# First layer of a two-layer graph kernel: ScalarE scales the five own rows, VectorE adds them, TensorE sums only the spilled chunks

## The chip, the core and the metric

The kernel runs on one core of a Trainium2 chip. Its engines are TensorE (PE, with PEld for the loading of weights), VectorE (DVE), ScalarE (ACT), GpSimd (POOL) and SyncE (SP); they run side by side and meet only at semaphores. The metric is the time of one execution in device microseconds, as the median of several.

## The reference, cut to what matters

There are 8192 rows `x` of 128 numbers and an adjacency of 8192 x 8192 int32, of which about one entry in a thousand is one, so some eight per row. Two layers follow each other; each normalises, takes a softmax over the neighbours of a row and adds a weighted sum of the neighbours' features:

```
h = relu(layernorm(x));  x = x + L0(h, adj, Wq, Wk)
h = relu(layernorm(x));  x = x + L1(h, adj, W, b_W, a_vec, b_a)

L0: att = softmax(where(adj > 0, cos(h Wk^T, h Wq^T), -9e15));   prop = att @ h
    rows without neighbours keep h;   result = 0.5 * prop + 0.5 * h
L1: e = leaky_relu(g @ a1 + g @ a2 + b_a) with g = h W^T + b_W;  result = softmax(where(adj > 0, e, -9e15)) @ g
```

The change lies in `att @ h` of L0.

## The kernel before, in words

**Tiles and lists.** The 8192 rows are 64 tiles of 128 rows, one row on each partition (`T = 64`). The kernel turns the dense adjacency into lists of neighbours. A row's first five neighbours are its *own* slots (`K = 5`). What a row has beyond five goes into *spilled* chunks of 128 edges, shared by eight tiles (`QT = 8`, 27 chunks for eight tiles): three or four new chunks come with each tile, and `SPAN` says which of them a tile can touch (four to six).

**The adjacency stream.** SyncE loads the adjacency (268 MB) in pieces of 1 MB, four to a tile, into a ring of six (`RING = 6`). TensorE folds each piece into keys (`folds`, L1000), after which the piece's place is free for the next load. VectorE takes the largest keys out (`extract`, L1372 to L1381), decodes them (`decode`) and sorts them into neighbour indices (`compact`, L1418 to L1440). All this is done several tiles ahead of their use: eight tiles at first, and then fewer (`LAGS`), in the last quarter four, where decode and compact of a pair of tiles lie in the same iteration (`soon`); before, compact comes one iteration after decode.

**The loop of the first layer.** Each engine has its own order written out, one iteration per tile:

- *TensorE:* half of the folds of a tile ahead, `weighted(t-4)`, small matmuls of the second layer's preparation, the other folds, and the matmuls that spread the owner rows over the edges of the spilled chunks (`owners`, L1025). Before the folds or after `weighted` come the offsets of the spilled edges (L1008, L1010), which need VectorE's `compact`.
- *ScalarE:* copies of the owner rows (`copy_owners`, L1172), the scores, one per slot, as a scaled sum over a product (L1190), their exponentials, three passes that make the owner masks (L1158 to L1162), and `diags`: five instructions that scale the identity matrix by the five weights of each row (L1209).
- *VectorE:* the weight matrices of the spilled chunks (`spill_weights`, L1491), the products of the own slots (L1474) and, once the gathers of the spilled chunks have landed, of the shared slots (L1481), the index selection for the next shared gathers (`select`, L1454 to L1463), `offsets`, `compact`, `extract`, `finish(t-5)` (L1497, L1498) and `decode`.
- *GpSimd:* for each tile five indirect gathers of own rows from `tab0` into `G` (L938) and three or four of shared rows into `Gc` (L946). The table's rows have 130 numbers (`ROW`): 128 features, a norm and a one. The own gathers of tile t wait until `weighted(t-5)` has read the buffer (`s_pv`; five buffers, `GR = 5`), the shared ones until the indices are written (`s_idx`).

**The weighted sum.** TensorE adds everything into one PSUM tile: for each spilled chunk its weight matrix times the gathered rows (L1037), and for each own slot the diagonal matrix of weights times the gathered rows (L1039; L1053 for the last tile, in two parts). The column of ones gives the sum of the weights. `finish` takes the reciprocal of that column and adds the scaled sum to the result:

```
nc.tensor.matmul(pv_ps[p][:, 0:ROW], diag[t % DR][:, s, :], G[q][:, s, :], start=False, stop=s == K - 1)   # L1039
link(nc.vector.reciprocal(den[p][:, :], pv_ps[p][:, ONE:ONE + 1]))                                          # L1497
nc.vector.scalar_tensor_tensor(out=res[:, t, :], in0=pv_ps[p][:, 0:D], scalar=den[p][:, :], in1=res[:, t, :], ...)
```

Waits written with `link` let VectorE go on only when its own instruction has ended. After each pair of tiles `finish` also starts the second layer's normalisation (`vector_var`).

**The second layer** (`lists_*`, L509 to L658) gathers again by the same lists, from `tab1`, and uses the tiles `diag` in the same way (L561, L594).

Of the kernel before, what the change touches and what calls it, by code (L numbers as in the profile page):

```python
# [46 lines left out]
def adjacency_layers(nc, x, adj, wq, wk, w, b_w, a_vec, b_a, out):  # L47
# [40 lines left out]
    GR, CR, HR, DR = 5, 20, 8, 3  # L88
# [22 lines left out]
    with ctx:  # L111
# [58 lines left out]
        diag = [sb(f"diag{p}", [P, K, D]) for p in range(DR)]  # L170
# [252 lines left out]
        s_dg, s_W, s_pv, s_fin = sem("l0_diag"), sem("l0_spill_weights"), sem("l0_weighted"), sem("l0_finished")  # L423
# [102 lines left out]
        def lists_tensor(pe):  # L526
# [25 lines left out]
            def weighted(t):  # L552
# [5 lines left out]
                for s in range(K + n):  # L558
                    lhs = diag[p][:, s, :] if s < K else WT[p][:, s - K, :]
# [12 lines left out]
        def lists_scalar(act):  # L572
# [12 lines left out]
            def own_weights(t):  # L585
# [7 lines left out]
                for s in range(K):  # L593
                    last = nc.scalar.activation(diag[p][:, s, :], ident[:, :], ACT.Copy, scale=sc[p][:, s:s + 1])  # L594
# [313 lines left out]
        with nc.Block() as block:  # L908
# [10 lines left out]
            def _(pool):  # L919
# [43 lines left out]
            def _(pe):  # L963
# [65 lines left out]
                def weighted(t):  # L1029
                    p, q, n = t % 2, t % GR, PAIRED[t % QT]  # L1030
# [12 lines left out]
                def weighted_last(t):  # L1043
                    p, q, n = t % 2, t % GR, PAIRED[t % QT]
                    pe.wait_ge(s_W, paired(t + 1))
                    pe.wait_ge(s_fin, t - 1)
                    for j in range(n):
                        v, s, e = shared(t, SPAN[t % QT][0] + j)
                        nc.tensor.matmul(pv_ps[p][:, 0:ROW], W[p][j], Gc[:, e, :], start=j == 0, stop=False)
                    for part, (a, b) in enumerate(((0, 3), (3, K))):  # L1050
# [66 lines left out]
            def _(act):  # L1117
# [511 lines left out]
```

## Time and profile before

| | us |
|---|---|
| median of 3 runs | 1575.17 (1573.13 to 1579.38) |
| the profiled execution | 1583.12 |
| its span, first to last instruction | 1581.1 |
| mean granted TensorE clock | 0.858 of full speed |

| engine | busy us | share of the span |
|---|---|---|
| PE | 1111.4 | 70% |
| PEld | 897.8 | 57% |
| POOL | 1078.0 | 68% |
| DVE | 1004.1 | 64% |
| ACT | 970.7 | 61% |

The shares are means over two layers with different limits. In the page's 40 slices of 39.5 us the DMA engines are busy at nine tenths or more through the first twenty and at two to three tenths from the 23rd on; the GB/s fall from about 390 to 60 at the same place. The first layer thus ends at about 895 us, the adjacency stream at about 811. The rows further down are read by stretch: one before 608 us, where the lists are made five tiles or more ahead, one from 608 to 811 us, where they are made four ahead, and the run out after 811 us. A bracket at the end of a timeline row is the time that the engine stood idle in front of it and what ended that.

### The profile page before, as it was taken

The numbers are of one execution on the slowest core, as the hardware profiler recorded it, in microseconds if no ns is written. First come the engines' busy times: TensorE is split into PE (matmuls) and PEld (weight loads), VectorE is DVE, ScalarE is ACT, GpSimd is POOL, SyncE is SP. The second block draws the span as 40 slices with busy tenths as digits, with TensorE's granted clock in tenths as the row PEclk, the third lists the DMA queues.
The fourth block names the chain that finished last, engine by engine and source line by source line (L and its number), as shares of the span: only waits on it lengthen the run. The fifth ranks groups of instructions, "written<-read, shape, count | busy, mean of one in ns | idle before, by whom it ended". The sixth has DMA issues, their size and how long they took to land.

```text
span 1581.1 us, 23122 instructions
## 1 busy us (share of the span) xinstructions
PE 1111.4 (70%) x6529; PEld 897.8 (57%) x6529; DVE 1004.1 (64%) x4123; ACT 970.7 (61%) x2795; POOL 1078.0 (68%) x1121
## 2 busy tenths in 40 slices
PE   6987778888769877878777456566556655565566
PEld 4664555565556655556556345565555655565455
DVE  6985698879786888777886334443444344434444
ACT  5653877788678678777778755444544454445433
POOL 2246777677666767666676377777777777777774
PEclk9997898989998999999897678788878778878888
DMA  9999999999999999999962122222222222222222
GB/s 360 420 364 395 379 398 399 401 363 399 392 396 333 398 395 381 387 398 398 394 220 53 45 58 60 60 61 60 61 59 60 61 60 60 60 61 60 61 58 46
DMA packets 90477, 358.52 MB, mean 227 GB/s; under 512 B 23653, under 2 KB 36328, under 8 KB 57576
## 3 DMA queue, kind: packets, MB, share of 16 engines
q1 hardware_dynamic: 49128, 277.05, 44.2%
q0 software_dynamic: 34304, 71.42, 18.0%
q10 hardware_dynamic: 6912, 8.52, 1.5%
q8 instruction: 54, 0.88, 0.2%
q14 instruction: 79, 0.65, 0.1%
HBM read 344.18 MB, written 12.72 MB: 226 GB/s over the span
## 4 chain that ended last, share of the span: by engine, by line
POOL 48%; issue 18%; DMA 16%; PE 10%; ACT 4%; DVE 3%; SPq 0%; ACTq 0%; POOLq 0%; DVEq 0%
POOL arena L521 19%; DMA arena<-in_adj_dram 14%; POOL arena L516 13%; POOL arena L938 10%; POOL arena L946 7%; PE ps L1000 3%; DMA arena<-tab,idx_shared 2%; PE ps L981 1%; PE ps L1025 1%; ACT prod L1190 1%; PE ps L1037 1%; PE ps L561 1%; PE ps L987 1%; PE ps L1010 0%; PE ps L1039 0%
## 5 line engine op out<-in xcount | busy, mean ns | idle before, releaser
L938 POOL DMA_INDIRECT arena<-tab,idx_own x320 | 327.0, 1022 | 116.7 <-issue 94.2
L521 POOL DMA_INDIRECT arena<-tab,idx_own x320 | 302.1, 944 | 97.5 <-issue 97.5
L537 PE MATMUL ps<-ident,arena 128*128 128x128 f32 x736 | 155.3, 388 | 281.1 <-DMA arena<-tab,idx_shared 281.1
L1000 PE MATMUL ps<-arena,fold 128*128 128x512 fp8e4 x1024 | 284.2, 417 | 72.7 <-DMA arena<-in_adj_dram 72.4
L537 PEld LDWEIGHTS ps<-ident,arena 128*128 128x128 f32 x736 | 137.6, 284 | 296.5 <-DMA arena<-tab,idx_shared 296.5
L946 POOL DMA_INDIRECT arena<-tab,idx_shared x216 | 204.7, 948 | 108.1 <-issue 54.9
L516 POOL DMA_INDIRECT arena<-tab,idx_shared x216 | 205.5, 951 | 86.6 <-issue 65.5
L1000 PEld LDWEIGHTS ps<-arena,fold 128*128 128x128 bf16 x1024 | 93.4, 101 | 218.2 <-DMA arena<-in_adj_dram 103.4
L581 ACT COPY arena<-ps 128x512 f32<-128x512 f32 (+1 forms) x120 | 52.9, 490 | 256.7 <-PE ps L548 249.9
L1190 ACT ACTIVATE prod<-prod,arena 128x128 f32<-128x128 f32 x528 | 203.4, 390 | 0.0
L644 DVE SCALAR_TENSOR_TENSOR arena<-ps,s_all,arena 128x512 f32<-128x512 f32 (+1 forms) x120 | 70.1, 624 | 194.1 <-PE ps L537 192.2
L1025 PE MATMUL ps<-arena,R 128*128 128x154 f32 x736 | 132.0, 337 | 51.2 <-ACT R L1162 51.2
L1025 PEld LDWEIGHTS ps<-arena,R 128*128 128x128 f32 x736 | 124.2, 224 | 68.6 <-ACT R L1162 54.5
L1172 ACT COPY arena<-ps 128x308 f32<-128x308 f32 (+1 forms) x88 | 39.9, 456 | 140.7 <-PE ps L1025 133.7
L561 PE MATMUL ps<-arena,diag 128*128 128x130 f32 x640 | 123.9, 364 | 2.0 <-issue 2.0
L561 PEld LDWEIGHTS ps<-arena,diag 128*128 128x128 f32 x640 | 120.2, 282 | 2.4 <-issue 2.4
L649 DVE TENSOR_SCALAR arena<-arena,s_all 128x5 f32<-128x5 f32 x64 | 14.7, 230 | 167.7 <-DMA arena<-tab,idx_own 167.7
L588 ACT ACTIVATE arena<-arena,negm 128x773 f32<-128x773 f32 (+1 forms) x64 | 58.5, 914 | 97.1 <-DVE negm L654 97.1
L561 PE MATMUL ps<-arena 128*128 128x130 f32 x736 | 103.3, 294 | 0.0
L594 ACT ACTIVATE diag<-ident,arena 128x128 f32<-128x128 f32 x320 | 100.4, 389 | 2.1
L561 PEld LDWEIGHTS ps<-arena 128*128 128x128 f32 x736 | 100.8, 215 | 0.0
L1481 DVE TENSOR_TENSOR prod<-arena 128x384 f32<-128x384 f32 (+3 forms) x72 | 39.6, 559 | 96.4 <-DMA arena<-tab,idx_shared 96.3
(197 smaller groups left out, 2511.7 us busy)
## 6 DMA issues: line engine op xcount, KB each, us to landing
arena<-in_adj_dram SPq DMA_DIRECT2D x256, 1024.0 KB, 14.5
arena<-tab,idx_own POOLq DMA_INDIRECT x640, 3.1
arena<-tab,idx_shared POOLq DMA_INDIRECT x432, 2.6
tab<-arena ACTq DMA_DIRECT2D x16, 260.0 KB, 7.5
tab<-tw ACTq DMA_DIRECT2D x32, 130.0 KB
res<-in_x_dram SPq DMA_DIRECT2D x8, 512.0 KB, 12.0
out_dram<-arena SPq DMA_DIRECT2D x64, 64.0 KB, 1.6
prod<-in_L_gnn_Wq_dram SPq DMA_DIRECT2D x1, 64.0 KB
```

The costliest lines, as they stand in the source:

```text
L516: pool.indirect_dma_start(out=GS[:, (C * h + c) % CR1, :], out_offset=None, in_=tab1, in_offset=bass.IndirectOffsetOnAxis(ap=idx_shared[:, ...
L521: pool.indirect_dma_start(out=GO[q][:, s, :], out_offset=None, in_=tab1, in_offset=bass.IndirectOffsetOnAxis(ap=idx_own[:, t, s:s + 1], ax ...
L537: last = nc.tensor.matmul(T_ps[c // 4][:, c % 4 * P:(c % 4 + 1) * P], GS[:, (C * h + first + c) % CR1, D:D + 1].to_broadcast([P, P]), iden ...
L561: last = nc.tensor.matmul(out_ps[p][:, 0:ROW], lhs, rhs, start=s == 0, stop=s == K + n - 1)
L588: nc.scalar.activation(sc[p][:, 0:K + n * P], sc[p][:, 0:K + n * P], ACT.Exp, bias=negm[:, p:p + 1]).then_inc(s_ex1, 1)
L594: last = nc.scalar.activation(diag[p][:, s, :], ident[:, :], ACT.Copy, scale=sc[p][:, s:s + 1])
L644: last = nc.vector.scalar_tensor_tensor(out=sc[p][:, a:a + w], in0=T_ps[b][:, 0:w], scalar=s1, in1=m[:, 4 * b * P:4 * b * P + w], op0=ALU. ...
L938: pool.indirect_dma_start(out=G[t % GR][:, s, :], out_offset=None, in_=tab0, in_offset=bass.IndirectOffsetOnAxis(ap=idx_own[:, t, s:s + 1] ...
L946: pool.indirect_dma_start(out=Gc[:, (C * (t // QT) + c) % CR, :], out_offset=None, in_=tab0, in_offset=bass.IndirectOffsetOnAxis(ap=idx_sh ...
L1000: last = nc.tensor.matmul(keys_ps[t % 2], fold[:, PIECE_BITS * f + b, :], ring8[m % RING][:, b * WORDS:(b + 1) * WORDS], start=False, stop ...
L1025: last = nc.tensor.matmul(E_ps[g % 2][:, k * REC:(k + 1) * REC], R[w % 2][:, at * P:(at + 1) * P], owner[:, w, :], start=w == of[0], stop= ...
L1190: last = nc.scalar.activation(prod[p][:, s, :], prod[p][:, s, :], ACT.Copy, scale=norm_of, accum_out=score[p][:, s:s + 1])
```

## The change

ScalarE's five instructions scale the gathered own rows instead of the identity and write `scaled`, [128, 5, 130], of which there are two (`diag` had three). VectorE adds the five in one reduction, `own_sum(t-3)`, into `own_of`, and `finish` adds the PSUM tile to it before the reciprocal. TensorE's `weighted` keeps only the matmuls of the spilled chunks; `weighted_last` goes. `G` is free when it has been scaled, so the own gathers wait for `s_dg` and the shared gathers take over the wait for `s_pv`. The second layer keeps its diagonal matrices, in the first 128 columns of `scaled`.

```
-    GR, CR, HR, DR = 5, 20, 8, 3
+    GR, CR, HR, DR = 5, 20, 8, 2
-        diag = [sb(f"diag{p}", [P, K, D]) for p in range(DR)]
+        scaled = [sb(f"scaled{p}", [P, K, ROW]) for p in range(DR)]
+        own_of = [sb(f"own_of{p}", [P, ROW]) for p in range(2)]
...
                 def gather_own(t, first, end, landed):
                     pool.wait_ge(s_own, t // 2 + 1)
+                    if t >= GR:
+                        pool.wait_ge(s_dg, t - GR + 1)
...
                 for t in range(T - 1):
+                    gather_own(t, 0, K, s_g[0][t % GR])
                     if t >= GR:
                         pool.wait_ge(s_pv, t - GR + 1)
-                    gather_own(t, 0, K, s_g[0][t % GR])
                     gather_shared(t)
...
                 def weighted(t):
                     pe.wait_ge(s_W, paired(t + 1))
-                    pe.wait_ge(s_dg, t + 1)
                     if t >= 2:
                         pe.wait_ge(s_fin, t - 1)
                     for j in range(n):
                         v, s, e = shared(t, SPAN[t % QT][0] + j)
-                        nc.tensor.matmul(pv_ps[p][:, 0:ROW], W[p][j], Gc[:, e, :], start=j == 0, stop=False)
-                    for s in range(K):
-                        last = nc.tensor.matmul(pv_ps[p][:, 0:ROW], diag[t % DR][:, s, :], G[q][:, s, :], start=False,
-                                                stop=s == K - 1)
-                    last.then_inc(s_pv, 1)
...
+                        last = nc.tensor.matmul(pv_ps[p][:, 0:ROW], W[p][j], Gc[:, e, :], start=j == 0, stop=j == n - 1)
                     last.then_inc(s_pv, 1)
...
-                def diags(t):
+                def scale_own(t):
                     act.wait_ge(s_ex, t + 1)
                     if t >= DR:
-                        act.wait_ge(s_pv, t - DR + 1)
+                        act.wait_ge(s_sum, t - DR + 1)
                     for s in range(K):
-                        last = nc.scalar.activation(diag[t % DR][:, s, :], ident[:, :], ACT.Copy, scale=weight[t % 4][:, s:s + 1])
+                        last = nc.scalar.activation(scaled[t % DR][:, s, :], G[t % GR][:, s, :], ACT.Copy,
+                                                    scale=weight[t % 4][:, s:s + 1])
                     last.then_inc(s_dg, 1)
...
+                def own_sum(t):
+                    dve.wait_ge(s_dg, t + 1 + t // (T - 1))
+                    if t >= 2:
+                        dve.wait_ge(s_fin, t - 1)
+                    nc.vector.tensor_reduce(own_of[t % 2][:, :], scaled[t % DR][:, :, :].rearrange("p s c -> p c s"), AX.X,
+                                            ALU.add).then_inc(s_sum, 1)
+
                 def finish(t):
                     p = t % 2
+                    dve.wait_ge(s_sum, t + 1)
                     dve.wait_ge(s_pv, t + 1)
-                    link(nc.vector.reciprocal(den[p][:, :], pv_ps[p][:, ONE:ONE + 1]))
-                    nc.vector.scalar_tensor_tensor(out=res[:, t, :], in0=pv_ps[p][:, 0:D], scalar=den[p][:, :],
+                    link(nc.vector.tensor_tensor(own_of[p][:, :], own_of[p][:, :], pv_ps[p][:, 0:ROW], ALU.add))
+                    link(nc.vector.reciprocal(den[p][:, :], own_of[p][:, ONE:ONE + 1]))
+                    nc.vector.scalar_tensor_tensor(out=res[:, t, :], in0=own_of[p][:, 0:D], scalar=den[p][:, :],
...
                     if t >= 5:
                         finish(t - 5)
+                    if t >= 3:
+                        own_sum(t - 3)
                     if t in decoded:
                         decode(decoded[t])
...
                 finish(T - 5)
+                own_sum(T - 3)
...
                 finish(T - 4)
+                own_sum(T - 2)
...
                 finish(T - 2)
+                own_sum(T - 1)
                 second.vector_stats(dve, link, PAIRS - 2)
                 finish(T - 1)
```

## Rows read from the trace of the kernel before

**Rows 1.** Busy time by stretch: stretch, its us, engines busy (instructions), clock, DMA share, GB/s.

```profile
207.00:592.00 385.00, 311.74 (x1836) 222.54 (x1835) 315.34 (x1522) 292.47 (x1003) 272.74 (x275) 0.92 1.00 387
...
608.00:811.00 203.00, 166.56 (x974) 119.39 (x973) 166.36 (x803) 155.56 (x535) 139.83 (x144) 0.91 1.00 388
811.00:895.00 84.00, 56.54 (x347) 51.83 (x345) 55.04 (x269) 64.93 (x239) 45.81 (x45) 0.78 0.23 52
```

**Rows 2.** Waits from 207 to 592 us: who, for whom, us in total, times, longest.

```profile
PE ps L1000 <- DMA arena<-in_adj_dram: 49.8, 37, 2.8
...
DVE prod L1481 <- DMA arena<-tab,idx_shared: 39.8, 25, 6.0
DVE sel L1454 <- ACT arena L1172: 10.2, 10, 2.3
DVE Wc L1491 <- PE ps L1039: 2.9, 2, 2.2
DVE sel L1454 <- ACT arena L1174: 2.9, 1, 2.9
...
POOL arena L938 <- PE ps L1039: 15.7, 10, 5.2
```

**Rows 3.** Waits from 608 to 811 us.

```profile
DVE prod L1481 <- DMA arena<-tab,idx_shared: 31.2, 11, 4.1
POOL arena L946 <- DVE idx_shared L1463: 23.2, 12, 3.8
...
PE ps L1000 <- DMA arena<-in_adj_dram: 2.9, 2, 1.9
```

**Rows 4.** Timeline of VectorE: start us, us, line, operation; the shared products of four tiles.

```profile
666.31 0.56 DVE L1481 TENSOR_TENSOR prod<-arena 128x384 f32<-128x384 f32 x1
...
676.83 0.56 DVE L1481 TENSOR_TENSOR prod<-arena 128x384 f32<-128x384 f32 x1 [3.00 <-DMA arena<-tab,idx_shared]
...
690.32 0.62 DVE L1481 TENSOR_TENSOR prod<-arena 128x128 f32<-128x128 f32 x2
...
702.09 0.69 DVE L1481 TENSOR_TENSOR prod<-arena 128x512 f32<-128x512 f32 x1 [3.85 <-DMA arena<-tab,idx_shared]
```

**Rows 5.** VectorE's instructions by line and shape: count, busy us, mean ns, idle before.

```profile
L653 DVE TENSOR_REDUCE negm<-arena 128x1 f32<-128x773 f32 x56 | 53.6, 958 | 1.9
...
L1498 DVE SCALAR_TENSOR_TENSOR res<-ps,den,res 128x128 f32<-128x128 f32 x64 | 22.5, 351 | 2.3
...
L614 DVE TENSOR_TENSOR h<-h,bias 128x128 f32<-128x128 f32 x64 | 18.7, 293 | 2.2
...
L1463 DVE TENSOR_REDUCE idx_shared<-hit 128x3 int32<-128x72 f32 x40 | 9.1, 229 | 1.4
...
L1463 DVE TENSOR_REDUCE idx_shared<-hit 128x4 int32<-128x96 f32 x24 | 6.1, 253 | 0.8
...
L653 DVE TENSOR_REDUCE negm<-arena 128x1 f32<-128x517 f32 x8 | 5.5, 692 | 0.3
...
L1568 DVE TENSOR_REDUCE checks<-arena 128x1 f32<-128x8 f32 x8 | 1.2, 157 | 0.0
...
L1562 DVE TENSOR_REDUCE st<-arena 128x1 f32<-128x64 f32 x1 | 0.3, 263 | 0.0
```

**Rows 6.** Line L1039 from 207 to 592 us: ns min/median/max, first and last start.

```profile
L1039 PE MATMUL ps<-arena,diag x330: 272/275/426, 206.8 to 589.1; 128*128 128x130 f32 x165
```

**Rows 7.** Timeline of ScalarE, one tile's five scalings.

```profile
670.08 1.55 ACT L1209 ACTIVATE diag<-ident,weight 128x128 f32<-128x128 f32 x5
```

**Rows 8.** Timeline at the end of the first layer: the last own sum and what waits for it.

```profile
884.41 1.28 PE L1053 MATMUL ps<-arena,diag 128*128 128x130 f32 x10
...
885.73 0.17 DVE L1497 RECIPROCAL den<-ps 128x1 f32<-128x1 f32 x1 [1.86 <-PE ps L1053]
```

**Rows 9.** Timeline of TensorE: the owner matmuls of two tiles.

```profile
680.79 1.84 PE L1025 MATMUL ps<-arena,R 128*128 128x154 f32 x12 [1.45 <-ACT R L1162]
...
838.16 3.45 PE L1025 MATMUL ps<-arena,R 128*128 128x154 f32 x12 [2.60 <-ACT R L1162]
```

More of the change, by code:

```diff
@@ L558, in weighted @@
                 for s in range(K + n):
-                    lhs = diag[p][:, s, :] if s < K else WT[p][:, s - K, :]
+                    lhs = scaled[p][:, s, 0:D] if s < K else WT[p][:, s - K, :]
                     rhs = GO[q][:, s, :] if s < K else GS[:, (C * h + first + s - K) % CR1, :]
@@ L593, in own_weights @@
                 for s in range(K):
-                    last = nc.scalar.activation(diag[p][:, s, :], ident[:, :], ACT.Copy, scale=sc[p][:, s:s + 1])
+                    last = nc.scalar.activation(scaled[p][:, s, 0:D], ident[:, :], ACT.Copy, scale=sc[p][:, s:s + 1])
                 last.then_inc(s_dg1, 1)
@@ L1036, in weighted @@
                         v, s, e = shared(t, SPAN[t % QT][0] + j)
-                        nc.tensor.matmul(pv_ps[p][:, 0:ROW], W[p][j], Gc[:, e, :], start=j == 0, stop=False)
-                    for s in range(K):
-                        last = nc.tensor.matmul(pv_ps[p][:, 0:ROW], diag[t % DR][:, s, :], G[q][:, s, :], start=False,
-                                                stop=s == K - 1)
-                    last.then_inc(s_pv, 1)
[L1043 to L1050, printed above, removed]
-                        pe.wait_ge(s_dg, t + 1 + part)
-                        for s in range(a, b):
-                            last = nc.tensor.matmul(pv_ps[p][:, 0:ROW], diag[t % DR][:, s, :], G[q][:, s, :], start=False,
-                                                    stop=s == K - 1)
+                        last = nc.tensor.matmul(pv_ps[p][:, 0:ROW], W[p][j], Gc[:, e, :], start=j == 0, stop=j == n - 1)
                     last.then_inc(s_pv, 1)
@@ L1109, in _ @@
                 second.tensor_pr(pe, PAIRS - 3)
-                weighted_last(T - 1)
+                weighted(T - 1)
                 for i in (PAIRS - 2, PAIRS - 1):
@@ L1214, in weights @@
                     exps(t)
-                    diags(t)
+                    scale_own(t)
                 def deviations(b):
@@ L1268, in _ @@
                     if t >= 2:
-                        diags(t - 2)
+                        scale_own(t - 2)
                     if t % 2 == 0 and t >= 8:
@@ L1288, in last_exps, with last_scale_own @@
                     nc.scalar.activation(weight[t % 4][:, first:end], score[t % 2][:, first:end], ACT.Exp).then_inc(s_ex, 1)
-                def last_diags(t, first, end, n):
+                def last_scale_own(t, first, end, n):
                     act.wait_ge(s_ex, t + n)
-                    act.wait_ge(s_pv, t - DR + 1)
+                    act.wait_ge(s_sum, t - DR + 1)
                     for s in range(first, end):
-                        last = nc.scalar.activation(diag[t % DR][:, s, :], ident[:, :], ACT.Copy, scale=weight[t % 4][:, s:s + 1])
+                        last = nc.scalar.activation(scaled[t % DR][:, s, :], G[t % GR][:, s, :], ACT.Copy,
+                                                    scale=weight[t % 4][:, s:s + 1])
                     last.then_inc(s_dg, 1)
@@ L1306, in _ @@
                 last_exps(T - 1, 0, 3, 6, 2)
-                last_diags(T - 1, 0, 3, 2)
+                last_scale_own(T - 1, 0, 3, 2)
                 second.scalar_h(act, PAIRS - 3)
@@ L1311, in _ @@
                 last_exps(T - 1, 3, K, 8, 3)
-                last_diags(T - 1, 3, K, 3)
+                last_scale_own(T - 1, 3, K, 3)
                 second.scalar_hT(act, PAIRS - 3)
```

5 lines of the change are left out of this document (3 added, 2 removed).

## The prediction

> **What bounds the kernel now.** I read the busy digits and the GB/s line of the page first, then busy time by stretch, then the waits of each stretch, then the order of instructions in one pair of tiles, and last the durations by shape. The first layer runs to about 895 us and the second from there on; the second is not touched except for the row length of a tile that five matmuls read, so the question is the first 895 us. There the DMA engines are full (share 1.00) and VectorE is the busiest compute engine, 315.3 of 385 us in the stretch from 207 to 592 us and 166.4 of 203 us from 608 to 811 us; from 811 to 895 us the stream has ended [rows 1].
>
> The two long stretches look alike in that view and differ in who waits. From 207 to 592 us TensorE waits 49.8 us for pieces of the adjacency: the stream sets the pace, and the engines have room. VectorE's listed waits come to 39.8 + 10.2 + 2.9 + 2.9 = 55.8 us [rows 2]. The stretch holds 33 tiles (330 matmul passes of the own sum at ten per tile, [rows 6]), so a tile takes 385 / 33 = 11.67 us and VectorE's own chain (385 - 55.8) / 33 = 9.98 us of it.
>
> From 608 to 811 us TensorE waits only 2.9 us for the adjacency, although DMA is as full as before; VectorE waits 31.2 us for shared gathers and GpSimd 23.2 us for VectorE's index reduction [rows 3]. The order shows why: here decode and compact of a pair lie in one iteration, and one tile in two has VectorE running without a stop, the next has it waiting. The product of the shared slots starts at 666.31 us with no idle before it, at 676.83 after 3.00 us, at 690.32 with none, at 702.09 after 3.85 us [rows 4]. So a loop closes over a pair: a heavy VectorE iteration (676.83 to 690.32, 13.5 us), then index reduction, gathers, landing, product (690.32 to 702.09, 11.8 us). This pair takes 24.0 us from product to product (666.31 to 690.32), the one begun a tile later 25.3. The stream allows about the same: 8.4 MB of adjacency and 1.1 MB of gathered rows a pair at the 388 GB/s of [rows 1] are 24.5 us. Both are at their limit.
>
> **The change part by part.**
>
> *Added on VectorE, per tile: one reduction of 5 x 130 elements with a step of 520 bytes, and one add of 130 columns.* No row has this reduction. From below: contiguous reductions of 517 and 773 elements take 692 and 958 ns [rows 5], so 650 elements take 692 + 133 x 1.04 = 830 ns. The nearest rows in kind are two reductions whose elements lie far apart in a row: 8 elements 157 ns, 64 elements 263 ns [rows 5], 1.89 ns an element, so 650 take 157 + 642 x 1.89 = 1370 ns. From above, the whole 263 ns per 64 elements: 2.67 us. That there are 130 outputs costs nothing: one output and 24 elements more cost 24 ns (229 to 253, [rows 5]). I take 1.37 us, since it is the same operation with the same kind of step. The Trainium skill ("SBUF — State Buffer", "Door 1: The DMA port swizzle") says that an access pays a penalty each time it moves to a new 16-byte line, which here is every element; "VectorE: DVE Perf Modes", in its errata section, prices an operation from SBUF at 58 + elements cycles of 0.96 GHz, which would be an estimate of 0.74 us. By that second page the sum below would be some 5 us smaller in the late stretch; the 64-element row sides with the first.
>
> The add of 130 columns with one input in PSUM: a two-input add of 128 columns is 293 ns, and the finish operation, with PSUM input, is 351 [rows 5]; I take 0.30 us, ends 0.29 and 0.35. The reciprocal and the scaled add keep their counts and lengths. Together 1.67 us a tile; ends 1.12 and 3.02 us.
>
> *Late stretch.* In the light iteration the 1.67 us lie under the waits of 3.00 and 3.85 us [rows 4]. In the heavy one nothing covers them: both operations stand ahead of decode and compact, so the next index reduction, for which GpSimd already waits, comes that much later. Eight pairs have this form: 8 x 1.67 = **+13.4 us** (8 x 1.12 = 9.0 at the low end, 8 x 3.02 = 24.2 at the high).
>
> *Middle stretch.* VectorE's chain becomes 9.98 + 1.67 = 11.65 us of the 11.67 there are. Were every wait of the right size, nothing would be lost. The waits for gathers are 25 in 33 tiles, so 8 tiles have none, 8 x 1.67 = 13.4 us that must be made up by a later wait; the six pieces in flight let VectorE be late for some tiles without stopping the stream. I take a third, **+4 us** (0 at the low end; at the high end 33 x (9.98 + 3.02) - 385 = 44).
>
> *Removed on TensorE:* ten passes of 275 ns, start to start 1.28 us a tile [rows 6, 8]. TensorE is idle for longer than that in both stretches [rows 2, 3], so I price it at nothing until the end. At the end of the layer it is on the path: the last tile's ten passes run from 884.41 us and VectorE's finish waits 1.86 us for them, to 885.73 [rows 8]. The weighted sum of the last tile now ends 1.28 us sooner; the own sum fits in before it, and the add puts 0.30 us back, so about 1 us is won, of which I count **-0.8 us**.
>
> *Changed on ScalarE:* five instructions as before, 1.55 us for the five [rows 7], with 130 columns instead of 128 and another input; at most 2/128 of that, 0.02 us a tile, hidden under its waits for TensorE. Their new wait is for the own sum two tiles back. Behind it on ScalarE stand the second layer's normalisation and the next copy of owners, for which VectorE's index selection waits. VectorE issues that sum one iteration before the one in which ScalarE asks for it, so I cost it at nothing; should it come late, each us goes to the selection.
>
> *VectorE's new waits:* the own sum waits for the scaled rows of three tiles back, which ScalarE issues before the owner copy that VectorE has already taken in this iteration; the finish's wait for the own sum is met two iterations earlier. Behind them stand decode and compact. Cost nothing.
>
> *Moved on GpSimd:* the own gathers (five a tile) now wait for the scaling instead of the weighted sum, one iteration earlier; the shared gathers take over the old wait. The removed wait is 15.7 us in 10 pieces, all in the middle stretch [rows 2], where the stream sets the pace. What is late next is the adjacency, then VectorE. I cost it at nothing; it is the ground of a rival.
>
> *Sum:* 13.4 + 4 - 0.8 = +16.6 us. The profiled execution took 1583.1 us (span 1581.1 and 2.0 around it) and would take 1599.7. The median of the runs shown is 1575.2, 0.5% below the profiled one, so the forecast for the median is **1592 us**. With the terms' low ends it is 1575.2 + 9.0 - 0.8 = 1583; with the high ends 1575.2 + 24.2 + 44 - 0.8 = 1643, which needs the price that I hold least likely.
>
> **The rivals.**
>
> *The stream hides it.* For: DMA share 1.00 in both stretches [rows 1], and a late consumer costs nothing while pieces are still in flight. If the pair's loop has slack that the rows don't show, because gathers land sooner when the adjacency queue runs dry for a moment, only the low price in the late stretch and part of it remains: +4 us less 0.8, 1578 us. Against: TensorE waits 2.9 us in 203 for the stream there [rows 3], so there is little slack to hide in.
>
> *Faster: GpSimd's early start decides.* The own gathers no longer stand behind the weighted sum, so after an iteration in which the adjacency was late GpSimd is ready when the indices come, and the shared gathers land sooner. Price: the longest removed wait, 5.2 us [rows 2], and the smaller ones where VectorE was waiting too, some 10 of 15.7 us. It decides if the reduction costs its low end and the pair's loop is not closed on VectorE: 1575.2 + 1 - 10 = 1566 us. Against: all ten waits lie where the stream is the limit.
>
> *Much slower: TensorE's clock.* The granted clock is 0.92 and 0.91 in the two stretches and 0.78 after them [rows 1]. With a tenth of its work gone TensorE is idle more before the owner matmuls, which take 1.84 us for a tile at 680.79 and 3.45 us at 838.16, after an idle time of 2.60 us in front [rows 9]. If most of them run at the lower level, 1.6 us stand between ScalarE's masks and the index selection; over 17 tiles of the late stretch that is 27 us less 1.28 x 8 of relief, on top of the forecast: 1609 us. The Trainium skill ("TensorE: Matmul & The Clock Gate", "Why this matters for your kernels") says that a kernel should leave no long idle gaps on TensorE or the clock falls to half. Against: ScalarE's waits cover part of it.
>
> *That it doesn't do what it says:* the passes leave TensorE in the diff, so only their price is in doubt, not their going.
>
> **How the numbers follow.** The forecast has 0.55, the stream 0.24, GpSimd's start 0.09, the clock 0.12. A measurement of this kernel tells about 0.5% from no change, 7.9 us: faster is below 1567.3, slower above 1583.1. The forecast's own range, 1583 to 1605, is nearly all slower; the stream's nearly all the same; GpSimd's start is mostly faster. That gives 0.07 faster, 0.28 the same, 0.65 slower. The range reaches down to the middle of the stream's case, 1574, and up to the clock's, 1612; below it lies about 0.11, above it about 0.09.
>
> **What would show it.** Right: a reduction near 1.37 us and an add near 0.30 in the durations; in the late stretch, iterations of 15 us instead of 13.5 every second tile and GpSimd waiting longer for the index reduction; VectorE's waits for gathers nearly gone in the middle stretch and TensorE's wait for the adjacency smaller; the DMA share under 1.00 in the late stretch. Wrong: an unchanged 24.0 us a pair (the stream), TensorE still waiting 50 us for pieces in the middle, a reduction below 0.9 us, the owner matmuls above 3 us in the late stretch (the clock), or ScalarE waiting for the own sum, which I priced at nothing.

## The result, and the profile after

After takes **1616.0 us** (median of 8, 1610.7 to 1618.0), before 1579.9 us (median of 8, 1573.1 to 1581.9): a ratio of 1.0234, 95% interval 1.0215 to 1.0252, so 36 us slower. The forecast was 1592 us with a range of 1574 to 1612; the direction was right, the size more than double the +16.6 us of my sum. (The forecast stood on a median before of 1575.2 us, so 4.7 of the 24 us between 1592 and 1616 are that base.) The profiled executions are 1617.4 us (span 1615.6) and 1583.1 us. All medians here are of executions in the fast state; one of f1's eleven, 2409.7 us, was in the slow one and is left out.

Busy time of after by stretch (stretch, its us, then busy us and instructions of PE, PEld, DVE, ACT, POOL, granted clock, DMA share, GB/s), which answers [rows 1]:

```profile
207.00:592.00 385.00, 295.74 (x1489) 198.61 (x1488) 351.36 (x1523) 284.05 (x974) 268.17 (x267) 0.84 0.98 378
608.00:811.00 203.00, 145.55 (x743) 98.70 (x742) 177.54 (x770) 149.46 (x520) 129.76 (x135) 0.81 0.96 362
811.00:895.00 84.00, 55.24 (x285) 43.38 (x285) 71.72 (x320) 59.98 (x203) 53.56 (x55) 0.74 0.46 148
```

TensorE does less, at a lower clock (0.84 and 0.81 for 0.92 and 0.91). VectorE is busy 351.4 of 385 us instead of 315.3. The DMA share falls and the stream still runs after 811 us.

Waits of after, first from 207 to 592 us, then from 608 to 811 us (engine, line, waited for: us, times, longest), for [rows 2, 3]:

```profile
PE ps L1012 <- DVE spill L1422: 50.9, 15, 7.3
PE ps L1029 <- ACT R L1148: 36.6, 14, 6.5
DVE prod L1469 <- DMA arena<-tab,idx_shared: 11.1, 8, 4.7
PE ps L1004 <- DMA arena<-in_adj_dram: 1.7, 1, 1.7
...
POOL arena L950 <- DVE idx_shared L1451: 30.7, 12, 5.4
DVE prod L1469 <- DMA arena<-tab,idx_shared: 16.8, 8, 3.1
```

The same wait at the offsets before, in the middle stretch:

```profile
PE ps L1008 <- DVE spill L1434: 9.4, 5, 3.2
```

In the middle stretch TensorE no longer waits for the stream (1.7 us for 49.8) but for VectorE (50.9 us at the offsets for 9.4), and VectorE hardly waits. The late loop that I described is there, and longer: GpSimd waits 30.7 us for the indices where it waited 23.2.

VectorE's shared products in after, the tiles of [rows 4]:

```profile
684.07 0.55 DVE L1469 TENSOR_TENSOR prod<-arena 128x384 f32<-128x384 f32 x1
693.43 0.56 DVE L1469 TENSOR_TENSOR prod<-arena 128x384 f32<-128x384 f32 x1 [0.32 <-DMA arena<-tab,idx_shared]
708.37 0.62 DVE L1469 TENSOR_TENSOR prod<-arena 128x128 f32<-128x128 f32 x2
720.63 0.69 DVE L1469 TENSOR_TENSOR prod<-arena 128x512 f32<-128x512 f32 x1 [3.09 <-DMA arena<-tab,idx_shared]
```

The heavy iteration takes 708.37 - 693.43 = 14.94 us where [rows 4] has 13.49. The light one behind it takes 12.26 where it had 11.77, the one ahead of it 9.36 where it had 10.52. Over the six iterations of each kind from 684 to 842 us of after, the heavy ones take 15.10 us in the mean for 13.33, and the light ones 11.28 for 10.85, which I had not foreseen, since VectorE waits in them anyway.

Where the time goes, by the start of the same tile's products in both traces: after is 2.3 us late at 207 us of before, 16.5 at 592, 31.0 at 811, 34.2 at 871, and 34.5 at the end. So about 14 us each in the middle and the late stretch, and 3.5 us from 811 us on, nearly all of it before 871 us.

The two new operations of VectorE in after (line, shapes, count, busy us, mean ns):

```profile
L1486 DVE TENSOR_REDUCE own_of<-scaled 128x130 f32<-128x650 f32 x64 | 83.4, 1302 | 3.5 <-issue 0.3
L1493 DVE TENSOR_TENSOR own_of<-own_of,ps 128x130 f32<-128x130 f32 x64 | 18.5, 290 | 3.1 <-PE ps L1040 1.3
```

They cost 1.59 us a tile; the forecast was 1.37 + 0.30.

### The profile page after: what moved, and what is told of

Same layout as the page of the kernel before. It is cut to its first block, busy times and chain, and to the rows that moved or that the text cites. A ratio compares the mean times of both kernels' runs of the same rounds, so it can differ in the third digit from the quotient of the medians.

```text
span 1615.6 us, 22103 instructions
## 1 busy us (share of the span) xinstructions
PE 1078.4 (67%) x5889; PEld 848.3 (53%) x5889; DVE 1099.6 (68%) x4251; ACT 970.6 (60%) x2795; POOL 1076.9 (67%) x1121
## 4 chain that ended last, share of the span: by engine, by line
POOL 35%; DVE 22%; PE 15%; issue 14%; DMA 12%; ACT 2%; SPq 0%; POOLq 0%; ACTq 0%; DVEq 0%
POOL arena L523 18%; POOL arena L518 13%; DMA arena<-tab,idx_shared 7%; PE ps L1004 5%; DMA arena<-in_adj_dram 4%; POOL arena L950 3%; PE ps L1029 2%; DVE own_of L1486 2%; PE ps L1014 2%; DVE Wc L1479 2%; DVE arena L1406 2%; DVE prod L1469 1%; DVE cand L1411 1%; PE ps L985 1%; DVE prod L1462 1%
## 5 line engine op out<-in xcount | busy, mean ns | idle before, releaser
L1004 PE MATMUL ps<-arena,fold 128*128 128x512 fp8e4 x1024 | 299.1, 440 | 22.1 <-DMA arena<-in_adj_dram 22.1
L1029 PE MATMUL ps<-arena,R 128*128 128x154 f32 x736 | 139.4, 350 | 93.1 <-ACT R L1148 93.1
L1004 PEld LDWEIGHTS ps<-arena,fold 128*128 128x128 bf16 x1024 | 101.7, 106 | 175.6 <-issue 64.6
L1029 PEld LDWEIGHTS ps<-arena,R 128*128 128x128 f32 x736 | 130.0, 234 | 115.8 <-ACT R L1148 101.5
L563 PE MATMUL ps<-arena,scaled 128*128 128x130 f32 x640 | 123.7, 363 | 2.0 <-issue 2.0
L563 PEld LDWEIGHTS ps<-arena,scaled 128*128 128x128 f32 x640 | 120.4, 283 | 2.4 <-issue 2.4
L590 ACT ACTIVATE arena<-arena,negm 128x773 f32<-128x773 f32 (+1 forms) x64 | 58.5, 914 | 98.2 <-DVE negm L656 98.1
L596 ACT ACTIVATE scaled<-ident,arena 128x128 f32<-128x128 f32 x320 | 100.4, 389 | 2.1
L1176 ACT ACTIVATION_READ_ACCUMULATOR prod<-prod,arena 128x1 f32 x528 | 100.6, 190 | 0.0
```

The source lines that it names most:

```text
L563: last = nc.tensor.matmul(out_ps[p][:, 0:ROW], lhs, rhs, start=s == 0, stop=s == K + n - 1)
L590: nc.scalar.activation(sc[p][:, 0:K + n * P], sc[p][:, 0:K + n * P], ACT.Exp, bias=negm[:, p:p + 1]).then_inc(s_ex1, 1)
L596: last = nc.scalar.activation(scaled[p][:, s, 0:D], ident[:, :], ACT.Copy, scale=sc[p][:, s:s + 1])
L1004: last = nc.tensor.matmul(keys_ps[t % 2], fold[:, PIECE_BITS * f + b, :], ring8[m % RING][:, b * WORDS:(b + 1) * WORDS], start=False, stop ...
L1029: last = nc.tensor.matmul(E_ps[g % 2][:, k * REC:(k + 1) * REC], R[w % 2][:, at * P:(at + 1) * P], owner[:, w, :], start=w == of[0], stop= ...
L1176: last = nc.scalar.activation(prod[p][:, s, :], prod[p][:, s, :], ACT.Copy, scale=norm_of, accum_out=score[p][:, s:s + 1])
```

## The experiments

The theory at the start (A): VectorE's operations are the whole cause, and my sum only undersized the middle stretch. Rivals: TensorE's clock, and GpSimd's new order of gathers. Times are medians; "of before" is the ratio with its 95% interval.

### Each part by itself

**e1**: before, with VectorE's two operations added. (`load_in` is a constant of 5 x 130 numbers with the same step.)

```
+                def own_load(t):
+                    loads.append(link.add(nc.vector.tensor_reduce(load_of[:, :], load_in, AX.X, ALU.max)))
...
                 def finish(t):
+                    link.wait(loads[-1])
+                    link(nc.vector.tensor_tensor(load_of[:, :], load_of[:, :], pv_ps[p][:, 0:ROW], ALU.add))
...
+                    if t >= 3:
+                        own_load(t - 3)
```

> The kernel before, with VectorE's two operations added and nothing else: per tile a reduction of five numbers a step of 520 bytes apart into 130 columns (here of a constant) in the place of own_sum, and an add of 130 columns with the PSUM tile in finish; TensorE still makes the own sums, GpSimd's waits are as before. Before has a median of 1579.9 us, after 1616.0. Theory A (VectorE's 1.6 us a tile is the whole cause: it fills VectorE's time in the middle stretch, and stands in the pair's loop in the late one): 1608 to 1618, with the middle stretch +12 to +16 and the late one +12 to +16. Rival B (TensorE's clock falls because a tenth of its work is gone): TensorE keeps its work and its 0.91, so only the forecast's +17 at most remain, 1580 to 1597. Rival C (GpSimd's new order of gathers delays something): also at most 1597.

Measured 1598.3 us, 1.0121 (1.0090 to 1.0152) of before: **+17.6 us**, though the reduction takes 1.29 us as in after. Theory A is wrong; this is my forecast's sum for VectorE, 17.4.

**e2**: after, with TensorE's amount of work restored.

```
                 def weighted(t):
...
+                    for j in range(K):
+                        nc.tensor.matmul(pv_ps[p][:, 256:256 + D], ident[:, :], ident[:, :], start=j == 0, stop=j == K - 1)
```

> The kernel after, with five fp32 matmuls of the identity by itself (128 columns) added to each tile's weighted sum, into columns that nobody reads, so that TensorE has about its old amount of work. After has a median of 1616.0 us, before 1579.9. Theory A (VectorE): TensorE's clock goes back to about 0.90 in the two long stretches and the time stays, 1612 to 1620 (at most 1.3 us more at the end of the first layer, where weighted is on the path). Rival B (the clock): 1590 to 1602, as the owner matmuls go back from 3.4 to 1.8 us. Rival C says the time stays, as A.

1611.7 us, 1.0201 (1.0171 to 1.0231). The granted clock returns to 0.89 in the middle stretch, the time hardly moves; the interval overlaps that of after.

**e3**: after without `own_sum` and without the add; the reciprocal is that of a constant column. ScalarE's wait for the sum goes with them, and the own rows are missing from the result, as in f1, f2, f4, j2, l1 and l2 below.

```
-                    link(nc.vector.tensor_tensor(own_of[p][:, :], own_of[p][:, :], pv_ps[p][:, 0:ROW], ALU.add))
-                    link(nc.vector.reciprocal(den[p][:, :], own_of[p][:, ONE:ONE + 1]))
+                    link(nc.vector.reciprocal(den[p][:, :], column[:, 0:1]))
```

> The kernel after without the reduction and without the add: the own rows are scaled by ScalarE and then left out of the result, and the reciprocal is that of a constant. TensorE has the reduced work, GpSimd the new order. After has a median of 1616.0 us, before 1579.9. Theory A (VectorE): 1572 to 1582, before's time or a few us less, with VectorE waiting for shared gathers again 35 to 50 us in the middle stretch. Rival B (clock): the low clock stays, 1596 to 1610. Rival C (GpSimd's order): 1596 to 1616.

1590.4 us, 1.0060 (1.0040 to 1.0081). This is the second blow to theory A: with VectorE's part gone, 10 us of loss remain.

**e4**: after, with the old order of the gathers. (The wait for the scaling moves out of `gather_own` into the loop.)

```
                 for t in range(T - 1):
+                    if t >= GR:
+                        pool.wait_ge(s_dg, t - GR + 1)
+                        pool.wait_ge(s_pv, t - GR + 1)
                     gather_own(t, 0, K, s_g[0][t % GR])
-                    if t >= GR:
-                        pool.wait_ge(s_pv, t - GR + 1)
                     gather_shared(t)
```

> The kernel after with the order of the gathers as before: the own gathers of tile t wait for the weighted sum of tile t-5 again, ahead of both kinds of gathers. After has a median of 1616.0 us. Theory A (VectorE): within 4 us of after, 1612 to 1620, rather no change, because GpSimd waits for VectorE's indices in either order. Rival C (the new order is a cause): 1585 to 1608. My faster rival, GpSimd's early start as a gain that the VectorE cost hides: 1621 to 1628.

1609.5 us, 1.0179 (1.0147 to 1.0210): 6.5 us less than after by the medians, 0.55% of before (9 us) by the ratios, more than A allowed.

### Which of the two makes up the 10 us

**f1, f2, f4** put e2's matmuls (f1), e4's order (f2) and both (f4) into e3; **f3** puts both into after.

> The kernel after without VectorE's reduction and add (own rows left out of the result, reciprocal of a constant, as in e3), and with the five idle fp32 matmuls of e2 in each weighted sum. Without these matmuls it took 1590.4 us where before took 1580.6; so 10 us of the change have nothing to do with VectorE's two operations. Theory D (they are TensorE's missing work: its clock falls and the folds and owner matmuls end later): 1577 to 1584, before's time, and a clock of 0.90 or more from 207 to 592 us. Theory E (they are GpSimd's new order of gathers): 1588 to 1593. If both have a share: 1583 to 1588.

> As e3 (the kernel after without VectorE's reduction and add, own rows left out of the result), with the own gathers waiting for the weighted sum again, as before. Theory E (GpSimd's order): 1577 to 1584, before's time. Theory D (TensorE's missing work): 1588 to 1593, with the clock at 0.86 in the middle as in e3.

> As e3 (no reduction, no add, own rows left out of the result), with the idle matmuls on TensorE and the old order of the gathers together. What is left of the change is ScalarE scaling gathered rows of 130 instead of the identity, and that nothing waits for it but the gathers. If D and E are all of the 10 us: 1577 to 1584. If ScalarE's new source or another part has a share: 1586 to 1593.

> The kernel after, complete, with the idle matmuls on TensorE and the old order of the gathers. The kernel before with VectorE's two operations alone took 1598.3. If TensorE's work and GpSimd's order are what the change does beside them, this is the same: 1594 to 1602. If their savings (about 5 us each in e2 and e4) only add up: 1603 to 1609. If something else holds it: 1610 or more.

f1 1589.6 us, 1.0061 (1.0042 to 1.0079), unchanged although the middle stretch runs at a clock of 0.90. f2 1582.3, 1.0023 (0.9999 to 1.0047). f4 1580.7, 1.0013 (0.9994 to 1.0032). So the order is what costs, and TensorE's missing work is not. f3 took 1607.3, 1.0173 (1.0142 to 1.0204), where e1's time was hoped for: something of 9 us, with intervals that just overlap, lay between.

Busy time of f1 and of e2 from 207 to 592 us, each in its fence: in the clock, the column before the last two, both are back near before's 0.92, and neither is back near before's time.

```profile
207.00:592.00 385.00, 318.60 (x1821) 228.40 (x1822) 313.31 (x1505) 290.86 (x1002) 269.17 (x273) 0.90 0.99 387
```

```profile
207.00:592.00 385.00, 317.57 (x1823) 228.30 (x1823) 353.50 (x1538) 286.01 (x985) 266.74 (x270) 0.89 0.98 380
```

### The forecast's terms, and three smaller parts

**h1** has e1's operations only up to iteration 43, **h2** only from 44 on.

```
-                    loads.append(link.add(nc.vector.tensor_reduce(load_of[:, :], load_in, AX.X, ALU.max)))
+                    if t + 3 < 44:
+                        loads.append(link.add(nc.vector.tensor_reduce(load_of[:, :], load_in, AX.X, ALU.max)))
```

> As e1 (the kernel before with VectorE's reduction and add and nothing else of the change, 1598.3 us where before had 1580.6), but with the two operations only up to iteration 43, which is the end of the middle stretch, and none in the late stretch. My forecast's term for the middle stretch is +4: 1581 to 1587. If the middle stretch is what I undersized (the aligned products of after have +14 there): 1591 to 1596.

> As e1, but with the two operations only from iteration 44 on, in the late stretch and the run out. My forecast's term is +13.4: 1591 to 1597. In the trace of e1 the products of the late stretch have fallen back by only 7.7 us: 1586 to 1590 by that. The two halves, h1 and h2, should add up to e1's +17.6 if the stretches don't touch each other.

h1 1590.0 us, 1.0071 (1.0043 to 1.0099), +10.8; h2 1594.3 us, 1.0090 (1.0062 to 1.0117), +15.1. By these medians the late term (+13.4) holds and the middle one (+4) is too small. Together they are 8 us more than e1's 17.6, which their intervals allow for: whether the two stretches add up stays open.

**g12**: f3 with a third `own_of` and with the last tile's own sum on TensorE as before.

```
-                    if t >= 2:
-                        dve.wait_ge(s_fin, t - 1)
-                    nc.vector.tensor_reduce(own_of[t % 2][:, :], ...
+                    if t >= 3:
+                        dve.wait_ge(s_fin, t - 2)
+                    nc.vector.tensor_reduce(own_of[t % 3][:, :], ...
...
-                weighted(T - 1)
+                weighted_last(T - 1)
```

> f3 (the kernel after with the idle matmuls on TensorE and the old order of the gathers, 1607.3 us) with two more parts undone: own_of has three buffers, so that own_sum doesn't wait for the finish operation issued just ahead of it (0.18 us of every tile on VectorE by the start times in the trace), and the last tile's own sum is made by TensorE in two parts as before (3 us at the end of the layer by the trace). If these two are what stands between f3 and e1: 1596 to 1602, e1's time. If something else does: 1604 to 1608.

1603.2 us, 1.0147 (1.0123 to 1.0171): 4 us less than f3, by intervals that overlap with f3's and with e1's. A part, not settled.

**c1**: after, with the five numbers of a column side by side in memory.

```
+        beside = [s.rearrange("p (c s) -> p s c", s=K) for s in scaled_at]
...
-                        last = nc.scalar.activation(scaled[t % DR][:, s, :], G[t % GR][:, s, :], ACT.Copy,
+                        last = nc.scalar.activation(beside[t % DR][:, s, :], G[t % GR][:, s, :], ACT.Copy,
```

> The kernel after, with the five scaled numbers of a column written side by side, so that VectorE's reduction reads without a step and ScalarE writes with a step of 20 bytes. If the step is what lengthens the reduction, it takes about 0.83 us instead of 1.30, the lower bound of my forecast, and the kernel 1607 to 1612 (0.47 us less a tile, in full in the eight heavy iterations and in part before). If the step costs nothing, the reduction stays at 1.3 us and the time within 3 us of after's 1616. If ScalarE's stepped writes are dearer than 0.31 us each, its line shows it.

1605.4 us, 1.0168 (1.0143 to 1.0193), about 10 us less than after. The same 650 numbers in c1, in VectorE's list by shape:

```profile
L1488 DVE TENSOR_REDUCE own_of<-scaled 128x130 f32<-128x650 f32 x64 | 53.1, 830 | 3.9 <-ACT scaled L1283 0.4 <-issue 0.3
```

And ScalarE's five scalings of one tile in its timeline (start, us):

```profile
707.79 1.70 ACT L1197 ACTIVATE scaled<-arena,weight 128x130 f32<-128x130 f32 x5
```

0.83 us for 1.30, and ScalarE pays 1.70 for 1.56 (after, at 712.91 us).

### What in the order costs

Two readings were left: the wait for the weighted sum now stands right ahead of the shared gathers (F), or the own gathers start earlier and share the DMA engines with the stream (G). **j1** loosens that wait by one tile in after, **j2** in e3; **j3** is after with c1, e4 and g12's parts put together.

```
                     gather_own(t, 0, K, s_g[0][t % GR])
-                    if t >= GR:
-                        pool.wait_ge(s_pv, t - GR + 1)
+                    if t > GR:
+                        pool.wait_ge(s_pv, t - GR)
                     gather_shared(t)
```

> The kernel after (1616 us), with the shared gathers waiting for the weighted sum six tiles back instead of five; the own gathers stay as early as in after. Theory F (the order costs time because the wait for the weighted sum now stands ahead of the shared gathers, for which VectorE waits): 1605 to 1611, as e4. Theory G (it costs time because the own gathers start earlier and share the DMA engines with the adjacency): no change, 1613 to 1619.

> As j1, but on e3 (the kernel after without VectorE's reduction and add, own rows left out of the result, 1590 us; with the old order 1582). Theory F: 1579 to 1585. Theory G: 1587 to 1593.

> The kernel after with all that the runs found put together: five numbers of a column side by side (10 us less in c1), the old order of the gathers (7 us less in e4), a third own_of and the last tile's own sum on TensorE (4 us less in g12); no idle matmuls. If these are independent parts: 1593 to 1598. If they share one loss: 1598 to 1606. I don't expect it under before's 1580, because with the own sums left out altogether (f2) the kernel takes 1582.

j1 1615.8 us, 1.0213 (1.0198 to 1.0228); j2 1590.8, 1.0059 (1.0046 to 1.0073): no change, which spoke for G. j3 1594.9, 1.0081 (1.0063 to 1.0099): the parts add up.

Then **l1, l2** moved e3's own gathers: they wait for the weighted sum six tiles back (l1) or four back (l2), with no wait left between own and shared gathers but the one for the indices. **l3** is before with four tiles back.

```
+                    if t >= GR:
+                        pool.wait_ge(s_dg, t - GR + 1)
+                    if t > GR:
+                        pool.wait_ge(s_pv, t - GR)
                     gather_own(t, 0, K, s_g[0][t % GR])
-                    if t >= GR:
-                        pool.wait_ge(s_pv, t - GR + 1)
                     gather_shared(t)
```

> The kernel after without VectorE's reduction and add (own rows left out of the result), with the own gathers waiting for the weighted sum of six tiles back: later than in e3 (1590 us), earlier than in f2 (five tiles back, 1582 us). Theory G (the start of the own gathers is what costs): between them, 1582 to 1590, nearer to e3 because a wait for six tiles back is seldom the last one. If it is some other side of the order: 1588 to 1592 or 1580 to 1584 alike; this run alone decides little, with l2 it gives the direction.

> As f2 (1582 us), with the own gathers waiting for the weighted sum of four tiles back, so later than ever before. Theory G in its simple form (an own gather is a cost to the stream or to the shared gathers whenever it runs ahead of need): not slower than f2, 1575 to 1583. If the own gathers then become late for their products, VectorE waits for them and the time is 1590 to 1620.

> The kernel before, with the own gathers of tile t waiting for the weighted sum of tile t-4 instead of t-5. Theory G in its simple form: 1570 to 1580 (before 1580). If they are late then: 1588 to 1620, as l2.

l1 1580.1 us, 1.0013 (0.9998 to 1.0028). It has j2's wait, as loose, in another place, and takes 0.46% of before less; in its trace no wait of an own gather is put down to TensorE, so the moved wait does not hold those gathers back. l2 1792.7, 1.1356 (1.1334 to 1.1378) and l3 1815.4, 1.1508 (1.1485 to 1.1532): later own gathers are far too late. In l3's middle stretch GpSimd waits 132.7 us for TensorE, VectorE 58.5 us for own gathers. So G falls on both sides: own gathers that TensorE does not hold back cost nothing in l1, and later ones cost far more.

The timelines then show what F and G both missed. Each fence is a tile in which GpSimd has long been waiting for the indices: the end of VectorE's index reduction (start + us), and the start of the first shared gather. After:

```profile
561.58 0.25 DVE L1451 TENSOR_REDUCE idx_shared<-hit 128x4 int32<-128x96 f32 x1
562.59 0.94 POOL L950 DMA_INDIRECT arena<-tab,idx_shared  x1 [3.66 <-DVE idx_shared L1451]
```

j1, the wait loosened:

```profile
562.54 0.25 DVE L1451 TENSOR_REDUCE idx_shared<-hit 128x4 int32<-128x96 f32 x1
563.55 0.94 POOL L950 DMA_INDIRECT arena<-tab,idx_shared  x1 [3.63 <-DVE idx_shared L1451]
```

e4, the old order:

```profile
556.96 0.25 DVE L1450 TENSOR_REDUCE idx_shared<-hit 128x4 int32<-128x96 f32 x1
557.48 0.94 POOL L948 DMA_INDIRECT arena<-tab,idx_shared  x1 [3.67 <-DVE idx_shared L1450]
```

l1:

```profile
547.58 0.25 DVE L1451 TENSOR_REDUCE idx_shared<-hit 128x4 int32<-128x96 f32 x1
548.10 0.94 POOL L948 DMA_INDIRECT arena<-tab,idx_shared  x1 [3.34 <-DVE idx_shared L1451]
```

From the indices to the gather it takes 562.59 - 561.83 = 0.76 us in after and in j1, 557.48 - 557.21 = 0.27 in e4 and in l1. Of the tiles 6 to 59 in which GpSimd waits there, 39 of 42 have between 0.7 and 0.8 us in after, 41 of 43 in j1, 33 of 34 in e3, 37 of 38 in j2; 31 of 35 have under 0.30 in before, 49 of 51 in e4, 34 of 35 in l1. It is not how long the second wait lasts and not when the gathers start, but that there are two waits right ahead of the gather. The Trainium skill ("Perfetto Trace Analysis", "Identifying Dependency Chains") says that an instruction that waits on several engines may have further instructions for its waits put in front of it. The traces agree. In after a semaphore instruction of GpSimd's queue (POOLq) stands at L948, the shared gathers' wait for the indices, once for each of the 59 tiles that have the second wait (the row gives the ns of one, then the first and last start):

```profile
L948 POOLq EVENT_SEMAPHORE  x59: 17/17/17, 188.4 to 897.6; - x59
```

e4 has them at L938, a wait of the own gathers, and at that of the shared ones only one, in the last tile:

```profile
L938 POOLq EVENT_SEMAPHORE  x59: 42/43/4461, 122.9 to 867.2; - x59
```

j1 and j2, whose second wait begins a tile later, have 58 at the shared gathers; l1 has its 59 at the own ones. The instruction itself takes 17 ns. The 0.48 us go by in the runs that have it ahead of the shared gathers; what they are spent on, no run here shows.

## Why the prediction was wrong, step by step

**VectorE's prices held.** 1.302 and 0.290 us were measured for 1.37 and 0.30. c1's 0.830 is the lower end that I gave, to the nanosecond, so the step is what makes the difference. The Trainium skill's rule of the 16-byte lines ("SBUF — State Buffer", "Door 1: The DMA port swizzle") agrees with that: the same 650 numbers take 0.47 us more when each lies in a line of its own. The Trainium skill's cycle table ("VectorE: DVE Perf Modes", errata section) gave an estimate of 0.74 us, which is under either measurement.

**The late stretch held in its mechanism; its size held by the median only.** h2 has +15.1 (9.8 to 18.5 by its ratio) for my +13.4. In h2's trace the six heavy iterations from 676 to 811 us of before grew by 1.18 to 1.68 us, 1.38 in the mean, where I had 1.67, and the light ones did not grow (0.1 us less in the mean). Its last shared product starts only 8.7 us later than before's; the other 5.0 us between the two spans (1594.8 and 1581.1) lie behind that product, where nearly nothing of the added work is left, and are not explained. So that e1's 17.6 meets my 17.4 is in part luck: its two halves, measured alone, differ from my terms and give 25.9 together.

**The middle stretch was undersized.** The term was a third of 13.4 us, +4; h1 has +10.8 (6.8 to 15.6 by its ratio). The mechanism was right, VectorE's chain fills the tile; e1's trace, of an execution 5 us under its median, is only 4.4 us late at 592 us, so the size rests on h1. The share that "six pieces in flight" would absorb was a guess. What I did not follow is where a late VectorE shows first: not at its own wait for gathers but at TensorE, which stands at the offsets, with two pieces' folds behind them. In h1, from 207 to 592 us:

```profile
PE ps L1010 <- DVE spill L1436: 30.0, 12, 5.1
PE ps L1002 <- DMA arena<-in_adj_dram: 23.3, 17, 3.2
```

The first row was 9.4 us before, the second 49.8 in [rows 2]: TensorE's wait for the stream is less than half as long, its wait for VectorE three times as long. That the waits which I wanted to spend on the new operations had been cover for something else is argued from these rows, not shown by a run.

**The step that failed outright is "Moved on GpSimd".** I compared the length of the wait that goes (15.7 us in 10 pieces) with that of the one that comes, and priced the move at nothing, with a gain as a rival. But the move also put a second wait directly ahead of the shared gathers, on the way from index reduction to product, which I had myself named as the loop of the late stretch. Five pairs of runs that differ in that price it: after less e4 0.55% of before, e3 less f2 0.37%, f1 less f4 0.48%, j2 less l1 0.46%, e2 less f3 0.28%, on average 0.43% or **7 us**; the intervals are apart in the first, third and fourth pair and overlap in the other two. That is less than 0.48 us in each of after's 42 tiles, 20 us, so not every such delay reaches the end. Whether it is what lengthens the light iterations stays open: in after they are 0.36 us longer than in e4 in the mean, but in e2, with the second wait, 0.31 us shorter than in f3, without it.

**VectorE's new waits "cost nothing", and the end won 0.8 us: both missed, by some 7 us together as far as the sum below tells.** `own_sum(t-3)` waits for `finish(t-5)`, which stands right ahead of it: in f3 it starts 0.45 us after the start of that operation (740.78 to 741.23), in e1, without that wait, 0.27 us (733.95 to 734.22); in g12, with the third buffer, it is 0.27 us again. And at the end of the first layer nearly nothing is won. After there, for [rows 8]:

```profile
915.92 1.29 DVE L1486 TENSOR_REDUCE own_of<-scaled 128x130 f32<-128x650 f32 x1
916.49 1.51 PE L1040 MATMUL ps<-arena,Wc 128*128 128x130 f32 x6
917.79 1.51 PE L1040 MATMUL ps<-arena,proj 128*128 128x130 f32 x6
919.40 0.29 DVE L1493 TENSOR_TENSOR own_of<-own_of,ps 128x130 f32<-128x130 f32 x1 [1.33 <-PE ps L1040]
```

The ten passes of [rows 8], 1.28 us, are gone from between the spilled chunks and VectorE's add. But the two groups of chunk passes take 1.51 us each here, where before's took 0.83 each (883.07 and 883.74 us), so 1.36 us more: TensorE runs them at its lower level, 1.2 GHz (a granted clock of 0.51 from 916.4 to 919.4 us), where it ran before's at 2.4 GHz (1.00 from 883 to 884.6 us). The last tile's reciprocal starts 34.0 us later than before's (885.73 to 919.73), its product 34.2 us, so 0.2 us is won. After also loses 3.2 us between 811 and 871 us; that these are VectorE's own sums ahead of the second layer's statistics is only argued. g12 puts third buffer and last tile together at about 4 us, within its error.

**ScalarE's new wait at nothing held.** In after none of its scalings waits for the own sum, and five of them take 1.56 us for 1.55.

**TensorE's relief at nothing held, and the rivals fell.** f2 and l1, with the own sums left out altogether, take 1582 and 1580 us: 1.28 us a tile off TensorE is worth nothing here. *The clock* did fall, but the passes that restore it change the time by 5 us (e2 against after), 1 (f3 against e4), 0 (f1 against e3) and 2 (f4 against f2), by the ratios, each within its error. The owner matmuls of after, for [rows 9]:

```profile
699.25 1.84 PE L1029 MATMUL ps<-arena,R 128*128 128x154 f32 x12 [2.57 <-ACT R L1148]
...
830.84 3.22 PE L1029 MATMUL ps<-arena,R 128*128 128x154 f32 x12 [2.34 <-ACT R L1148]
```

Both lengths occur, as they did before. Between 608 and 811 us one tile of 16 is above 3 us in after, none of 17 before, and the mean is 2.06 us for 1.84. *The stream hides it* fell with the wait of 1.7 us. *GpSimd's early start* went the other way.

**The sum as measured.** After, e2, e3, e4 and f1 to f4 are the eight combinations of three parts, each there or undone. By their ratios VectorE's own sums with all their waits cost 25 us (22 to 27 in four pairs), the second wait 7, TensorE's missing work 2 (0 to 5), and f4, with all three undone, is 2 us over before, the last two within their error. That is some 36 of the 37 us of the ratio. My sum had 16.6 us for the first part and nothing for the others. Of the 25 us the operations alone are 17.6 (e1), so the new waits and the end make up some 7, though e1's interval reaches to 24.0. About 4 of the 7 are g12's two parts; I name no cause for the rest.

## What to carry to other kernels

When a wait is moved, count the waits that then stand directly ahead of each instruction on the loop, not only how long each lasts; a wait that is always met is best put ahead of an earlier instruction. Before work is shifted from one engine to another, ask what the relief is worth by leaving the work out: here nothing, so that any price on the other engine is a loss. And let a reduction read its numbers side by side where the writer can lay them so: 10 us here, for 0.14 us a tile at the writer.

## What the runs showed of the hardware

Two waits in a row ahead of an indirect gather on GpSimd made it start 0.75 us after the event it waited for, one wait 0.27 us, in nearly every one of some 35 to 50 tiles a run. With two, GpSimd's queue had one more semaphore instruction, of 17 ns, at the gather's line of waits. A reduction of 5 x 130 fp32 numbers took 1.30 us with a step of 520 bytes and 0.83 us without; ScalarE's five writes with a step of 20 bytes took 1.70 us for 1.56.
